# EPS of the variances added on GpSimd, ternary scales folded into copies, and the rounding offset taken off in ScalarE's evictions

## The chip, the cores and the metric

The kernel runs on the 8 cores of one Trainium2 chip. The batch of 32 is split over the cores, 4 samples each, and every core runs the same program; nothing is exchanged. The metric is the device time of the slowest core in microseconds.

## What is computed

Twelve sublayers act on x (32 x 128 tokens x 128 wide), four layers of attention, cross attention and feed-forward; each is followed by a layer norm of x plus the sublayer's result. The change touches three things in it: the layer norm, weights that are rounded to three values, and activations that are rounded to 8 bits. Cut to these (W of layer 1's attention are 24 blocks of 128 rows for q, k and v, and one for the output):

```python
x = (x + y - mean(x + y)) * rsqrt(var(x + y) + 1e-5)          # behind each of the 12 sublayers

def weight_quant(w):                       # ternary; the mean over one head's rows (l1a) or over all of w (l1f, l3f)
    scale = 1 / clip(mean(abs(w)), 1e-5)
    return clip(round(w * scale), -1, 1) / scale

def act_quant(x):                          # one scale for each token
    scale = 127 / clip(max(abs(x), -1), 1e-5)
    return clip(round(x * scale), -128, 127) / scale

# l1f: h = gelu(act_quant(layernorm(x)) @ W1.T + b1);  out = act_quant(layernorm(h)) @ W2.T + b2
# l3f: h = silu(act_quant(x) @ Wg.T) * (act_quant(x) @ Wu.T);  out = act_quant(h) @ Wd.T
```

## The kernel before

A stage is one sublayer: l0a, l0x, l0f, l1a, l1x, l1f, l2a, l2x, l2f, l3a, l3x, l3f (layer, and a for attention, x for cross attention, f for feed-forward). x stays in SBUF for the whole program as 4 tiles (t = 0 to 3) of 128 tokens by 128 features. Stages l0a, l0f, l2a and l2f work on two lanes of two tiles each; in l0x, l1a, l1x, l2x and l3a a lane takes its two tiles one after the other; in l1f, l3x and l3f each tile has a program of its own.

Every stage is written, for each engine and lane or tile, as a generator that yields between steps. The table ORDER holds, for each of TensorE, ScalarE, GpSimd and VectorE, the sequence in which these steps are put into the engine's instruction stream, so steps of different lanes and neighbouring stages stand between each other. In an engine's stream the order is fixed; a step that has to wait holds all behind it. Semaphores, one for each hand-over, tie the engines together. SyncE issues all DMAs: weights of a stage are loaded when the stage two before it is done on all engines.

**Norm** (class Norm, L1640 to L1683): VectorE takes moments (bn_stats, bn_aggr), adds EPS to the variance (L1660), GpSimd raises to the power -0.5 (L1676), and VectorE applies mean and reciprocal deviation (L1682, or L1665 and L1671 where there is a weight and a bias). There are 68 such norms of a tile or lane.

**Ternary weights of l1a** (`ternary_weights`): VectorE sums absolute values (L1536, L1537), scales each block of rows and adds ROUND = 12582912, which rounds to an integer (L1551), clips from above and takes ROUND off (L1555, L1556). ScalarE clips from below as relu(w + 1) (L1620, L1621), takes the one off and multiplies by the block's scale (L1627, 25 instructions). TensorE turns the 32 blocks (L1611), ScalarE copies them back (L1633). These steps, named `ternary` in ORDER, lie in the time of l0x and l0f. The rounding of the weights of l1f and l3f runs on GpSimd (L1576 to L1590).

**Queries of l1a**: ScalarE copies them from PSUM with the factor HD ** -0.5, 512 columns at a time (L1286).

**Rounded activations** (class TokenQuant): VectorE takes the largest absolute value, its scale and reciprocal (L1698 to L1702), multiplies and adds ROUND (L1706, f32), takes ROUND off into bf16 (L1710); TensorE turns the bf16 tile (L1760, L1767, L2286, L2295), ScalarE copies it out of PSUM. The factor that undoes both scales is a product on VectorE (L1808, L1827, L2329, L2339).

## Time and profile before

| | us |
|---|---|
| median of 3 runs | 508.14 (506.05 to 523.12) |
| profiled execution | 507.73 |
| its slowest core's span | 506.0 (the cores: 500.3 to 506.0) |
| busy: TensorE | 401.3 |
| busy: VectorE | 348.9 |
| busy: ScalarE | 240.6 |
| busy: GpSimd | 111.4 |

No engine is busy for the whole span, and shares over the whole span hide that the stages differ: in one ScalarE is full, in another TensorE or VectorE. The reading therefore goes by stretches of time, and within a stretch by which engine has no idle time and what the others wait for. TensorE's clock has two levels, and the trace gives the granted mean of a stretch as a share of the full one (1.00 is 2.4 GHz, 0.50 is 1.2 GHz).

### The profile page before, as it was taken

What the parts mean: (1) busy time and instruction counts of PE and PEld (TensorE: products, weight loads), DVE (VectorE), ACT (ScalarE), POOL (GpSimd) and SP (SyncE); (2) the same over time, 40 slices, a digit from 0 to 9 for tenths busy, and PEclk for the clock granted to TensorE, in tenths of its full rate; (3) what the DMA queues carried; (4) which work ended last, traced back from release to release, by engine and by line L of the source; (5) the groups of instructions that cost most, each with busy time, mean ns of one, the idle gap of its engine ahead of it and who ended that gap; (6) DMA issues with size and microseconds to landing.
All of it is one profiled execution on the core that took longest, in us unless ns stands there. A gap on an engine that the chain in (4) does not pass through costs nothing.

```text
span 506.0 us, 8473 instructions; the slowest of 8 cores (500.3 to 506.0 us)
## 1 busy us (share of the span) xinstructions
PE 401.3 (79%) x2920; PEld 318.9 (63%) x2920; DVE 348.9 (69%) x1060; ACT 240.6 (48%) x665; POOL 111.4 (22%) x151
## 2 busy tenths in 40 slices
...
GB/s 166 244 4 92 1 0 1 1 3 168 0 1 1 1 80 1 0 2 2 34 209 0 1 194 58 0 168 1 1 31 68 1 1 2 1 0 2 0 1 21
DMA packets 10128, 19.75 MB, mean 39 GB/s; under 512 B 2502, under 2 KB 6534, under 8 KB 9574
## 3 DMA queue, kind: packets, MB, share of 16 engines
...
## 4 chain that ended last, share of the span: by engine, by line
PE 53%; DVE 19%; ACT 12%; issue 9%; DMA 2%; POOL 2%; SPq 2%; POOLq 1%; DVEq 0%; ACTq 0%
PE bank L861 5%; PE bank L1126 4%; PE bank L849 4%; PE bank L850 4%; PE bank L1136 4%; PE bank L1238 4%; PE bank L1146 4%; ACT l2x_e L700 3%; PE bank L1167 3%; PE bank L1218 3%; PE bank L610 2%; ACT w_l1a_qkv L1627 2%; PE bank L1156 2%; PE bank L597 1%; ACT l0x_e L700 1%
## 5 line engine op out<-in xcount | busy, mean ns | idle before, releaser
L894 ACT ACTIVATE l2f_sg<-bank 128x256 f32<-128x256 f32 x32 | 11.8, 384 | 26.9 <-PE bank L850 26.9
L943 DVE TENSOR_TENSOR l2f_h<-l2f_sg,bank 128x256 f32<-128x256 f32 x32 | 12.9, 418 | 15.7 <-ACT l2f_sg L894 15.5
L849 PE MATMUL bank<-l2f_xT,l2f_w_l2f_w 128*128 128x256 f32 x64 | 20.4, 402 | 0.0
L850 PE MATMUL bank<-l2f_xT,l2f_w_l2f_w 128*128 128x256 f32 x64 | 20.0, 395 | 0.0
L1311 ACT ACTIVATE l1a_e<-bank,l1a_top 128x128 f32<-128x128 f32 x64 | 17.2, 409 | 4.8 <-DVE l1a_top L1406 4.8
L861 PEld LDWEIGHTS bank<-l2f_w_l2f_w,l2f_h 128*128 128x128 f32 x128 | 18.1, 196 | 1.7 <-DVE l2f_h L943 0.6
L861 PE MATMUL bank<-l2f_w_l2f_w,l2f_h 128*128 128x128 f32 x128 | 18.7, 280 | 0.3 <-DVE l2f_h L943 0.3
L700 ACT ACTIVATE l0x_e<-bank,l0x_top 128x77 f32<-128x77 f32 x64 | 14.9, 383 | 4.7 <-DVE l0x_top L737 4.6
L700 ACT ACTIVATE l2x_e<-l2x_e,l2x_top 128x77 f32<-128x77 f32 x64 | 16.6, 354 | 0.2 <-DVE l2x_top L737 0.2
L1406 DVE TENSOR_REDUCE l1a_top<-bank 128x4 f32<-128x512 f32 x16 | 10.4, 685 | 8.1 <-PE bank L1172 8.0
L1311 ACT ACTIVATE l1x_e<-bank,l1x_top 128x77 f32<-128x77 f32 x64 | 14.9, 358 | 2.2 <-DVE l1x_top L1406 2.2
L1408 DVE TENSOR_TENSOR l3a_w<-bank,w_const 128x512 f32<-128x512 f32 x16 | 10.0, 682 | 8.5 <-PE bank L1167 8.5
L527 POOL TENSOR_TENSOR l0x_kspread<-l0x_kT,w_const 128x1232 f32<-128x1232 f32 x4 | 9.6, 2399 | 27.3 <-ACT l0x_kT L679 27.3
L1218 PEld LDWEIGHTS bank<-l3a_v,l3a_w 128*128 128x128 f32 x128 | 14.7, 192 | 0.8 <-issue 0.8
L1218 PE MATMUL bank<-l3a_v,l3a_w 128*128 128x65 f32 x128 | 14.8, 274 | 0.1
L597 PE MATMUL bank<-l0x_kspread,l0x_q 128*128 128x462 f32 (+1 forms) x24 | 12.4, 605 | 2.4 <-DVE l0x_q L755 2.3
L1676 POOL TENSOR_TENSOR l1f_n_rstd<-l1f_n_ve,w_const 128x1 f32<-128x1 f32 x12 | 8.4, 696 | 26.5 <-DVE l1f_n_ve L1660 26.5
L610 PE MATMUL bank<-w_ident,l2x_e 128*77 128x128 f32 x64 | 11.4, 343 | 3.4 <-ACT l2x_e L700 3.1
L1676 POOL TENSOR_TENSOR l3a_n_rstd<-l3a_n_ve,w_const 128x1 f32<-128x1 f32 x4 | 2.2, 560 | 53.6 <-DVE l3a_n_ve L1660 53.6
L850 PEld LDWEIGHTS bank<-l2f_xT,l2f_w_l2f_w 128*128 128x128 f32 x64 | 12.7, 199 | 1.9
L1676 POOL TENSOR_TENSOR l3x_n_rstd<-l3x_n_ve,w_const 128x1 f32<-128x1 f32 x12 | 6.6, 553 | 32.0 <-DVE l3x_n_ve L1660 31.8
L1414 DVE TENSOR_REDUCE l1a_sums<-l1a_e 128x16 f32<-128x2048 f32 x4 | 9.1, 2285 | 5.8 <-ACT l1a_e L1311 5.8
...
## 6 DMA issues: line engine op xcount, KB each, us to landing
...
```

What stands on the lines that cost most here:

```text
L597: last = pe.matmul(out, q[:, p, :], kspread[:, p, h0:h1, :], start=True, stop=not masked)
L610: last = pe.transpose(bank[p][c][0:S2, j * T:(j + 1) * T], e[:, p, 4 * j + c, :], core.ident)
L700: last = act.activation(e[:, p, h, :], src, ACT.Exp, bias=top[:, p, h:h + 1])
L849: pe.matmul(pg(c, p)[0:m, :], wg, res.xT[:, p, :], start=True, stop=True)
L850: pe.matmul(pu(c, p)[0:m, :], wu, res.xT[:, p, :], start=True, stop=True).then_inc(hidden_done[p], 1)
L861: last = pe.matmul(ybank(y, p)[:, b * D:(b + 1) * D], h[:, p, c % buffers, b * T:(b + 1) * T], w, start=(k == 0 and b == 0), stop=(k == le ...
L1126: last = pe.matmul(bank[p][Q[half]][:, (c % 4) * T:(c % 4 + 1) * T], wq[:, c * 128:(c + 1) * 128], xT[:, p, :], start=True, stop=True)
L1136: last = pe.matmul(bank[p][KB[half]][:, (c % 4) * K:(c % 4 + 1) * K], wk[:, c * 128:(c + 1) * 128], src, start=True, stop=True)
L1146: pe.matmul(bank[p][V[half]][0:K, :], src, wv[:, half * 512:(half + 1) * 512], start=True, stop=True).then_inc(v_done, 1)
L1218: last = pe.matmul(bank[p][OB[c]][:, (h - h0) * (HD + 1):(h - h0 + 1) * (HD + 1)], w[:, p, place[h], :], v[:, p, h, :], start=True, stop=True)
L1238: last = pe.matmul(bank[p][Y][:, 0:D], (oT[:, p] if soft else oT)[:, c, :], wo[:, c, :], start=(c == 0), stop=(c == 7 and not bias_row))
L1311: last = act.activation(e[:, p, h, :], scores_in(p, c)[:, h - h0, :], ACT.Exp, bias=top[:, p, h:h + 1])
```

## The change

- **EPS.** The addition goes from VectorE (L1660) to GpSimd, right before the power (new L1677, L1679).
- **Ternary weights of l1a.** VectorE clips on both sides while the offset ROUND is still on, and takes it off the output weights together with a multiplication by their common scale. ScalarE's lift and rescale (L1620, L1621, L1627) are gone. TensorE turns q, k and v weights with the offset on, and ScalarE's copy back takes it off by a bias (`less_round`). The scales of q and k, with HD ** -0.5, are multiplied in where the queries are copied (four instructions of 128 columns for one of 512, L1288); the scales of v are multiplied in where the turned output weights are copied (eight of 128 columns for two of 512).
- **Rounded activations.** VectorE no longer takes ROUND off (L1710 is gone); TensorE turns the f32 tile with the offset on, and ScalarE's eviction takes it off by the bias, into bf16. The factors (L1808, L1827, L2329, L2339) go to GpSimd, as steps of their own.
- **Order.** ORDER is written anew on all four engines.

```diff
--- before.py
+++ after.py
...
     "scalar": """
-        l0a0*2 l0a1*2 l0x0 l0a0 l0a1 l0a0 l0a1 l0x1 l0a0*2 l0a1*2 l0x0 l0x1 l0x0*3 l0x1 l0x0*2 l0x1*2 l0x0*3
...
+        l0a0 l0a1 l0a0 l0a1 l0a0 l0a1 l0x0 l0a0*3 l0x1 l0a1 l0x0 l0a1*2 l0x1 l0x0*10 l0x1*8 l0x0 l0x1*2
...
             if soft:
                 for half in range(2):
                     act.wait_ge(q_done, count(t, 2, half))
+                    if kind == "window":
+                        for c in range(4 * half, 4 * half + 4):
+                            last = act.activation(whole[:, p, c, :], bank[p][Q[half]][:, (c % 4) * T:(c % 4 + 1) * T],
+                                                  ACT.Copy, scale=core.score_scale[:, c:c + 1])
+                        last.then_inc(q_ready, 1)
+                        continue
                     act.activation(whole[:, p, 4 * half:4 * half + 4, :].rearrange("p c t -> p (c t)"), bank[p][Q[half]][:, :],
                                    ACT.Copy, scale=HD ** -0.5).then_inc(q_ready, 1)
...
     core.rounded = core.sb("rounded", [P, k, 512], BF16)
     part, row_scale, row_inv = core.sb("row_part", [P, nb + 1]), core.sb("row_scale", [P, nb + 1]), core.sb("row_inv", [P, nb + 1])
-    row_less, lifted, scaled = core.sb("row_less", [P, nb + 1]), core.nc.alloc_semaphore("ternary_lifted"), core.nc.alloc_semaphore("ternary_scaled")
...
         dve.wait_ge(step, 2)
-        dve.reciprocal(row_inv[:, :], row_scale[:, :])
-        dve.tensor_scalar(row_less[:, :], row_scale[:, :], -1.0, None, ALU.mult).then_inc(step, 1)
+        dve.reciprocal(row_inv[:, :], row_scale[:, :]).then_inc(step, 1)
         yield
         dve.wait_ge(step, 3)
         for j, w in enumerate(rows):
             if j and j % 6 == 0:
                 yield
-            last = dve.tensor_scalar(w, w, row_inv[:, j:j + 1], ROUND, ALU.mult, ALU.add)
-        last.then_inc(step, 1)
+            dve.tensor_scalar(w, w, row_inv[:, j:j + 1], ROUND, ALU.mult, ALU.add)
+        dve.scalar_tensor_tensor(core.score_scale[:, :], row_scale[:, 0:8], HD ** -0.5, row_scale[:, 8:16], ALU.mult, ALU.mult
+                                 ).then_inc(step, 1)
         yield
         dve.wait_ge(step, 4)
-        dve.tensor_scalar(w_qkv[:, :, :], w_qkv[:, :, :], ROUND + 1, -ROUND, ALU.min, ALU.add)
-        dve.tensor_scalar(w_out[:, :], w_out[:, :], ROUND + 1, -ROUND, ALU.min, ALU.add).then_inc(step, 1)
+
+        dve.tensor_scalar(w_out[:, :], w_out[:, :], ROUND + 1, ROUND - 1, ALU.min, ALU.max).then_inc(clipped, 1)
+        dve.tensor_scalar(w_qkv[:, :, :], w_qkv[:, :, :], ROUND + 1, ROUND - 1, ALU.min, ALU.max)
+        dve.wait_ge(clipped, 1)
+        dve.tensor_scalar(w_out[:, :], w_out[:, :], -ROUND, row_scale[:, nb:nb + 1], ALU.add, ALU.mult).then_inc(step, 1)
         yield
...
+        pe.wait_ge(step, 5)
         for n in range(8):
             yield
...
             last.then_inc(turned, 1)
 
     def scalar(act):
-
-
-        yield
-        act.wait_ge(core.filled, 1)
-        act.wait_ge(step, 5)
-        act.activation(w_qkv[:, :, :], w_qkv[:, :, :], ACT.Relu, bias=core.ones_sq[:, 0:1])
-        act.activation(w_out[:, :], w_out[:, :], ACT.Relu, bias=core.ones_sq[:, 0:1]).then_inc(lifted, 1)
-        yield
-        act.wait_ge(lifted, 1)
-        for j, w in enumerate(rows):
-            if j and j % 6 == 0:
-                yield
-            last = act.activation(w, w, ACT.Identity, scale=row_scale[:, j:j + 1], bias=row_less[:, j:j + 1])
-        last.then_inc(scaled, 1)
         for n in range(8):
             yield
             act.wait_ge(turned, n + 1)
-            dst = w_qkv[:, 4 * n:4 * (n + 1), :].rearrange("p c d -> p (c d)") if n < 6 else w_out[:, 512 * (n - 6):512 * (n - 5)]
-            act.activation(dst, core.bank[n % 2][3][:, :], ACT.Copy).then_inc(core.ternary_turned, 1)
+            if n < 6:
+                act.activation(w_qkv[:, 4 * n:4 * (n + 1), :].rearrange("p c d -> p (c d)"), core.bank[n % 2][3][:, :],
+                               ACT.Identity, bias=core.less_round[:, 0:1]).then_inc(core.ternary_turned, 1)
+                continue
+
+            for j in range(4):
+                c = 4 * (n - 6) + j
+                last = act.activation(w_out[:, 128 * c:128 * (c + 1)], core.bank[n % 2][3][:, 128 * j:128 * (j + 1)],
+                                      ACT.Copy, scale=row_scale[:, 16 + c:17 + c])
+            last.then_inc(core.ternary_turned, 1)
...
         last.then_inc(self.var_ready, 1)
-        dve.wait_ge(self.var_ready, n)
-        dve.tensor_scalar(self.ve[:, p, :], self.mv[:, p, :, 1], EPS, None, ALU.add).then_inc(self.eps_added, 1)
 
     def dve_centre(self, dve, p, n, dst, src, w):
...
 
     def pool_rstd(self, pool, p, n):
+        pool.wait_ge(self.var_ready, n)
+        pool.tensor_scalar(self.ve[:, p, :], self.mv[:, p, :, 1], EPS, None, ALU.add).then_inc(self.eps_added, 1)
         pool.wait_ge(self.eps_added, n)
...
 
-    def integers(self, dve, t, n):
-        dve.wait_ge(self.rounded, n)
-        dve.tensor_scalar(self.q[:, t], self.t[:, t], -ROUND, None, ALU.add).then_inc(self.ready, 1)
 
 
...
         yield
+        pool.wait_ge(q1.back_ready, n)
+        pool.tensor_scalar(f1[:, t, :], q1.back[:, t, :], mean[:, 0:1], None, ALU.mult).then_inc(f1_ready, 1)
...
         n2.pool_rstd(pool, t, n)
+        yield
+        pool.wait_ge(q2.back_ready, n)
+        pool.tensor_scalar(f2[:, t, :], q2.back[:, t, :], mean[:, 1:2], None, ALU.mult).then_inc(f2_ready, 1)
...
             pe.wait_ge(sum_ready, n - LANES)
-        pe.wait_ge(q1.ready, n)
-        pe.transpose(bank[t][:, :].bitcast(BF16)[:, 0:T], q1.q[:, t, 0, :], core.identb[:, :]).then_inc(a_turned, 1)
+        pe.wait_ge(q1.rounded, n)
+        pe.transpose(bank[t][:, 0:T], q1.t[:, t, 0, :], core.ident).then_inc(a_turned, 1)
         yield
         pe.wait_ge(aT_ready, n)
         pe.matmul(bank[t][:, :], aT[:, t, :], w1[:, :], start=True, stop=True).then_inc(h_done, 1)
         yield
-        pe.wait_ge(q2.ready, n)
+        pe.wait_ge(q2.rounded, n)
         for c in range(C):
-            last = pe.transpose(bank[t][:, :].bitcast(BF16)[:, c * T:(c + 1) * T], q2.q[:, t, 0, c * 128:(c + 1) * 128],
-                                core.identb[:, :])
...
         act.wait_ge(a_turned, n)
-        act.activation(aT[:, t, :], bank[t][:, :].bitcast(BF16)[:, 0:T], ACT.Copy).then_inc(aT_ready, 1)
+        act.activation(aT[:, t, :], bank[t][:, 0:T], ACT.Identity, bias=core.less_round[:, 0:1]).then_inc(aT_ready, 1)
         yield
         act.wait_ge(h_biased, n)
         act.activation(u[:, t, 0, :], h[:, t, 0, :], ACT.Gelu).then_inc(gelu_ready, 1)
         yield
         act.wait_ge(h_turned, n)
-        act.activation(hT[:, t, :], bank[t][:, :].bitcast(BF16)[:, 0:C * T], ACT.Copy).then_inc(hT_ready, 1)
+        act.activation(hT[:, t, :], bank[t][:, :], ACT.Identity, bias=core.less_round[:, 0:1]).then_inc(hT_ready, 1)
 
     @st.on("vector", B)
...
-        q1.integers(dve, t, n)
-        dve.tensor_scalar(f1[:, t, :], q1.back[:, t, :], mean[:, 0:1], None, ALU.mult).then_inc(f1_ready, 1)
...
     def _(pool, t):
         yield
+        pool.wait_ge(q1.back_ready, t + 1)
+        pool.tensor_scalar(f[:, t, 0:2], mean[:, 0:2], q1.back[:, t, 0:1], None, ALU.mult).then_inc(f_ready, 1)
+        yield
+        pool.wait_ge(q2.back_ready, t + 1)
+        pool.tensor_scalar(f[:, t, 2:3], q2.back[:, t, :], mean[:, 2:3], None, ALU.mult).then_inc(f2_ready, 1)
+        yield
...
         yield
         q1.round(dve, t, n, x_t)
-        q1.integers(dve, t, n)
-        dve.tensor_scalar(f[:, t, 0:2], mean[:, 0:2], q1.back[:, t, 0:1], None, ALU.mult).then_inc(f_ready, 1)
-        yield
+        yield
+        dve.wait_ge(f_ready, n)
         dve.wait_ge(silu_ready, n)
```

What the new table does can be seen at three places. On ScalarE, in the middle of l0x (the names l0x_ are that stage's, w_l1a_ the ternary weights), before:

```order
L1620 ACTIVATE w_l1a_qkv<-w_l1a_qkv,ones_sq 128x3072
L1621 ACTIVATE w_l1a_out<-w_l1a_out,ones_sq 128x1024
L683 ACTIVATE l0x_xT<-bank 128x128
L686 ACTIVATE l0x_v_raw<-bank 77x128
L715 ACTIVATE l0x_rT<-bank 128x128
L720 ACTIVATE l0x_y<-bank 128x128
L700 ACTIVATE l0x_e<-bank,l0x_top 128x77 x16
L1627 ACTIVATE w_l1a_qkv<-w_l1a_qkv,row_less,row_scale 128x128 x6
L720 ACTIVATE l0x_y<-bank 128x128
L700 ACTIVATE l0x_e<-bank,l0x_top 128x77 x6
```

and after, from the same tile's copies on:

```order
L683 ACTIVATE l0x_xT<-bank 128x128
L686 ACTIVATE l0x_v_raw<-bank 77x128
L715 ACTIVATE l0x_rT<-bank 128x128
L700 ACTIVATE l0x_e<-bank,l0x_top 128x77 x16
L708 ACTIVATE l0x_eT<-bank 77x512
L720 ACTIVATE l0x_y<-bank 128x128
L700 ACTIVATE l0x_e<-bank,l0x_top 128x77 x6
L708 ACTIVATE l0x_eT<-bank 77x512 x3
```

No step of the ternary weights is left between the exponentials. On VectorE, where l0x takes its first maxima of scores (l0x_top) and the weights of l1a are scaled, before:

```order
L334 TENSOR_SCALAR w_x<-l0a_r,l0a_res_mv,l0a_res_rstd 128x128 x2
L1551 TENSOR_SCALAR w_l1a_qkv<-w_l1a_qkv,row_inv 128x128 x6
L737 TENSOR_REDUCE l0x_top<-bank 128x6
L1551 TENSOR_SCALAR w_l1a_qkv<-w_l1a_qkv,row_inv 128x128 x6
L737 TENSOR_REDUCE l0x_top<-bank 128x6
```

and after:

```order
L737 TENSOR_REDUCE l0x_top<-bank 128x6
L334 TENSOR_SCALAR w_x<-l0a_r,l0a_res_mv,l0a_res_rstd 128x128 x2
L755 TENSOR_SCALAR l0x_q<-bank,w_cols 128x128
L737 TENSOR_REDUCE l0x_top<-bank 128x6
L737 TENSOR_REDUCE l0x_top<-bank 128x4
L1546 TENSOR_SCALAR row_scale<-row_part 128x24
L1547 TENSOR_SCALAR row_scale<-row_part 128x1
L1550 RECIPROCAL row_inv<-row_scale 128x25
L737 TENSOR_REDUCE l0x_top<-bank 128x6
L1556 TENSOR_SCALAR w_l1a_qkv<-w_l1a_qkv,row_inv 128x128 x6
```

Four maxima stand ahead of the first six scalings. On VectorE, near the end of the program (l3f), before:

```order
L1706 TENSOR_SCALAR l3f_q_t<-l3f_h,l3f_q_scale 128x512
L1710 TENSOR_SCALAR l3f_q_q<-l3f_q_t 128x512
L2339 TENSOR_SCALAR l3f_f<-l3f_q_back,mean 128x1
L1706 TENSOR_SCALAR l3f_q_t<-l3f_h,l3f_q_scale 128x512
L1710 TENSOR_SCALAR l3f_q_q<-l3f_q_t 128x512
L2339 TENSOR_SCALAR l3f_f<-l3f_q_back,mean 128x1
L2343 SCALAR_TENSOR_TENSOR l3f_r<-bank,l3f_f,w_x 128x128
L1653 BN_STATS l3f_n_bn<-l3f_r 128x6
L1657 BN_AGGR l3f_n_mv<-l3f_n_bn 128x2
L1660 TENSOR_SCALAR l3f_n_ve<-l3f_n_mv 128x1
```

and after:

```order
L1709 TENSOR_SCALAR l3f_q_t<-l3f_h,l3f_q_scale 128x512 x2
L2346 SCALAR_TENSOR_TENSOR l3f_r<-bank,l3f_f,w_x 128x128
L1656 BN_STATS l3f_n_bn<-l3f_r 128x6
L1660 BN_AGGR l3f_n_mv<-l3f_n_bn 128x2
L2337 SCALAR_TENSOR_TENSOR l3f_h<-bank,l3f_f,l3f_sg 128x512
```

The two rounded tiles follow each other with nothing between, the addition of EPS is gone, and the last tile's product of gate and up now stands behind the first tile's moments.

## Rows read from the trace of the kernel before

**Rows 1.** Stretches of the span (from:to us): length, busy time (and instructions) by engine, granted clock, DMA

```profile
48.00:60.00 12.00, 11.42 (x95) 6.87 (x94) 10.17 (x20) 10.99 (x32) 5.37 (x6) 1.00 0.01 1
60.00:68.00 8.00, 4.36 (x50) 2.97 (x49) 6.04 (x14) 8.00 (x30) 0.56 (x1) 0.79 0.00 0
68.00:80.00 12.00, 7.23 (x56) 5.24 (x55) 4.47 (x14) 10.88 (x27) 1.97 (x4) 0.64 0.00 0
80.00:92.00 12.00, 11.41 (x41) 9.85 (x42) 5.43 (x32) 5.58 (x9) 0.03 (x1) 0.50 0.00 1
...
111.00:178.00 67.00, 64.23 (x585) 51.40 (x585) 41.02 (x86) 42.82 (x115) 22.90 (x28) 1.00 0.09 33
...
226.00:250.00 24.00, 14.21 (x141) 11.14 (x137) 22.15 (x70) 11.07 (x27) 7.23 (x12) 0.98 0.01 4
...
428.00:468.00 40.00, 28.22 (x168) 22.24 (x166) 36.98 (x153) 13.55 (x48) 4.38 (x8) 0.96 0.00 1
...
484.00:500.00 16.00, 8.11 (x41) 3.46 (x39) 14.97 (x53) 5.71 (x10) 1.18 (x3) 0.50 0.00 1
```

The busy columns are TensorE's matmuls, its weight loads, VectorE, ScalarE, GpSimd.

**Rows 2.** The chain of waits in l0x: start us, us, engine and what

```profile
51.36 2.86 ACT w_l1a_qkv L1620
54.22 1.04 ACT w_l1a_out L1621
...
59.44 2.29 ACT w_l1a_qkv L1627 x6
...
78.37 0.68 PE bank L311 x2
```

**Rows 3.** Groups of instructions, ScalarE's rescale of the output weights

```profile
L1627 ACT ACTIVATE w_l1a_out<-w_l1a_out,row_less,row_scale 128x1024 f32<-128x1024 f32 x1 | 1.2, 1240 | 0.0
```

**Rows 4.** VectorE's instructions in order of time, ahead of the exponentials

```profile
35.51 1.26 DVE L1551 TENSOR_SCALAR w_l1a_qkv<-w_l1a_qkv,row_inv 128x128 f32<-128x128 f32 x6
```

**Rows 5.** ScalarE in l1a: the queries' group, and exponentials in the chain of waits

```profile
L1286 ACT ACTIVATE l1a_qT<-bank 128x512 f32<-128x512 f32 x8 | 4.8, 600 | 4.4 <-PE bank L1126 4.3
...
163.61 3.18 ACT l1a_e L1311 x12
```

**Rows 6.** VectorE's instructions in order of time, l3f

```profile
495.80 0.47 DVE L1706 TENSOR_SCALAR l3f_q_t<-l3f_h,l3f_q_scale 128x512 f32<-128x512 f32 x1
496.31 0.43 DVE L1710 TENSOR_SCALAR l3f_q_q<-l3f_q_t 128x512 bf16<-128x512 f32 x1
496.65 0.21 DVE L2339 TENSOR_SCALAR l3f_f<-l3f_q_back,mean 128x1 f32<-128x1 f32 x1
496.77 0.48 DVE L1706 TENSOR_SCALAR l3f_q_t<-l3f_h,l3f_q_scale 128x512 f32<-128x512 f32 x1
...
489.34 0.23 DVE L1710 TENSOR_SCALAR l3f_q_q<-l3f_q_t 128x128 bf16<-128x128 f32 x1
```

**Rows 7.** TensorE's turns at half clock, in order of time: f32, then bf16

```profile
88.20 1.09 PE L1611 MATMUL bank<-w_ident,w_l1a_qkv 128*128 128x128 f32 x4
...
497.77 0.61 PE L2295 MATMUL bank<-identb,l3f_q_q 128*128 128x128 bf16 x4 [0.31 <-DVE l3f_q_q L1710]
```

**Rows 8.** Groups of ScalarE's 128x128 evictions with two columns, and with none

```profile
L1277 ACT ACTIVATE l1x_xT<-bank,w_cols 128x128 f32<-128x128 f32 x4 | 1.8, 460 | 6.1 <-PE bank L1116 6.1
...
L1344 ACT ACTIVATE l1x_y<-bank 128x128 f32<-128x128 f32 x4 | 1.1, 276 | 4.4 <-PE bank L2397 4.3
```

**Rows 9.** A norm in order of time, one held, and two groups of GpSimd

```profile
501.23 0.15 DVE L1660 TENSOR_SCALAR l3f_n_ve<-l3f_n_mv 128x1 f32<-128x1 f32 x1
501.30 0.34 DVE L1682 TENSOR_SCALAR w_x<-l3f_r,l3f_n_mv,l3f_n_rstd 128x128 f32<-128x128 f32 x1
501.46 0.58 POOL L1676 TENSOR_TENSOR l3f_n_rstd<-l3f_n_ve,w_const 128x1 f32<-128x1 f32 x1 [0.96 <-DVE l3f_n_ve L1660]
...
232.47 0.98 POOL L1676 TENSOR_TENSOR l1f_n_rstd<-l1f_n_ve,w_const 128x1 f32<-128x1 f32 x1 [0.40 <-DVE l1f_n_ve L1660]
...
L2624 POOL MEMSET const-float32-0.0<- 128x1 f32 x1 | 0.1, 104 | 0.2 <-issue 0.2
L537 POOL TENSOR_TENSOR l0x_v<-l0x_v_raw,w_wide 77x128 f32<-77x128 f32 x4 | 1.8, 450 | 2.4 <-ACT l0x_v_raw L686 2.2 <-issue 0.3
```

More of the change, by code:

```diff
@@ new lines @@
+        l0a0*2 l0x0 l0a1 l0x1 l0a1 l0a0 l0a1 l0a0*3 l0x0 l0a1 l0x0 l0a1*2 l0x0 l0x1 l0x0 l0x1 l0x0*2 l0x1*2
+        l0x0 l0x1 l0x0*6 l0x1*2 l0x0*5 l0x1*4 l0x0 l0x1*2 l0x0 l0x1*4 l0x0*2 l0x1*2 l0x0 l0x1 l0x0*7 l0x1*8
+        l0f0 l0x1*2 l0f0*4 l0f1*2 ternary*2 l0f1 l0f0*2 l0f1*2 l0f0*2 l0f1*2 l0f0*2 ternary l0f1*2 ternary
+        l0f0*2 ternary*4 l0f1*2 ternary l1a0 l0f1*2 l1a0*2 l1a1 l1a0 l1a1*2 l1a0 l1a1 l1a0*2 l1a1 l1a0*3
+        l1a1*2 l1a0*2 l1a1 l1a0 l1a1*2 l1a0*3 l1a1*2 l1a0*2 l1a1 l1a0 l1a1*5 l1a0*2 l1a1 l1a0*3 l1a1*4 l1a0*5
@@ new lines @@
+    "gpsimd": """
+        l0x0*5 l0x1 l0a0*2 l0a1*2 l0x0*2 l0x1*2 l0x0 l0x1 l0x0*3 l0x1 l0x0*2 l0x1*4 ternary*3 l0f0*2 l1a0*2
+        l1a1*2 l0f1*2 l1a0*2 ternary l1a1*2 l1a0 l1x0 l1a1 ternary*2 l1x1 ternary l1a0 l1a1 l1x0 l1x1 l1a0*2
+        l1a1*2 l1x0 ternary l1x0 ternary*4 l1x1*2 ternary*3 l1x0 l1f0 l1x0 l1f0*2 l1x1 l1f1*3 l1x1 l1f0 l1f1
+        l1x0*2 l1f2 l1f0 l1x1*2 l1f2 l1f1 l1f3 l1f2 l1f0*2 l1f2 l1f1*2 l1f3*2 l2x0*2 l1f3 l1f2 l2x0 l1f3 l2x0
+        l1f2*2 l1f3*2 l2a0*2 l2x0 l2x1 l2x0 l2a1*2 l2x0*2 l2x1*2 l2x0 l2x1 l2x0 l2x1 l2x0 l2x1 l2x0*2 l2x1*3
+        l3a0 l3a1 l2f0*2 l2f1*2 l3a0 l3a1 l3x0 l3x3 l3x2 l3a0*2 l3x0 l3a1*2 l3x1 l3x0 l3x1 l3x2 l3x3 l3x0
+        l3x1 l3x0 l3x2 l3x3 l3x1 l3x0*2 l3x2 l3x1*2 l3x3 l3x2*2 l3f0 l3f1 l3x3*2 l3f0 l3f2 l3f3 l3f0*2 l3f1
+        l3f2 l3f3 l3f1*2 l3f2*2 l3f3*2""",
@@ L1764, in _ @@
         yield
-        pe.wait_ge(q2.ready, n)
+        pe.wait_ge(q2.rounded, n)
         for c in range(C):
-            last = pe.transpose(bank[t][:, :].bitcast(BF16)[:, c * T:(c + 1) * T], q2.q[:, t, 0, c * 128:(c + 1) * 128],
-                                core.identb[:, :])
+            last = pe.transpose(bank[t][:, c * T:(c + 1) * T], q2.t[:, t, 0, c * 128:(c + 1) * 128], core.ident)
         last.then_inc(h_turned, 1)
@@ L1825, in _ @@
         q2.round(dve, t, n, u[:, t])
-        q2.integers(dve, t, n)
-        dve.tensor_scalar(f2[:, t, :], q2.back[:, t, :], mean[:, 1:2], None, ALU.mult).then_inc(f2_ready, 1)
         yield
@@ L2291, in _ @@
         yield
-        pe.wait_ge(q2.ready, n)
+        pe.wait_ge(q2.rounded, n)
         for c in range(C):
-            last = pe.transpose(gates[t][:, :].bitcast(BF16)[:, c * T:(c + 1) * T], q2.q[:, t, 0, c * 128:(c + 1) * 128],
-                                core.identb[:, :])
+            last = pe.transpose(gates[t][:, c * T:(c + 1) * T], q2.t[:, t, 0, c * 128:(c + 1) * 128], core.ident)
         last.then_inc(h_turned, 1)
@@ L2308, in _ @@
         act.wait_ge(a_turned, n)
-        act.activation(aT[:, t, :], gates[t][:, :].bitcast(BF16)[:, 0:T], ACT.Copy).then_inc(aT_ready, 1)
+        act.activation(aT[:, t, :], gates[t][:, 0:T], ACT.Identity, bias=core.less_round[:, 0:1]).then_inc(aT_ready, 1)
         yield
```

122 lines of the change are left out of this document (54 added, 68 removed).

## The prediction, written before the changed kernel ran

> **What bounds the kernel now.** I read the stretches first: busy time of each engine in pieces of the span, with TensorE's granted clock [rows 1]. From 48 to 60 us TensorE (11.42 of 12) and ScalarE (10.99) are both full; from 60 to 68 us ScalarE is busy the whole time and TensorE 4.36 of 8; from 68 to 80 us ScalarE 10.88 of 12 and TensorE 7.23. This is the masked cross attention l0x. Behind it, 80 to 92 us, TensorE is full again but at 0.50 of its clock (1.2 GHz). From 111 to 178 us (windowed attention l1a) TensorE has 64.2 of 67 us. From 226 to 250 us (end of l1x, l1f), from 428 to 468 us (l3x) and from 484 to 500 us (l3f) it is VectorE: 22.15 of 24, 36.98 of 40, 14.97 of 16.
>
> Next comes the chain of waits. It runs through ScalarE in l0x, and a good part of that is the ternary weights of l1a: the lift by one, 2.86 and 1.04 us, and four groups of six rescales of 2.3 us each, of which the first is shown, until TensorE turns x for the next stage at 78.37 us [rows 2]. Last come single instructions, for prices.
>
> The profiled execution took 507.7 us (span 506.0); the median of the runs is 508.1, so the sum holds for either.
>
> **The change part by part.**
>
> A. Ternary weights on ScalarE. Removed are lift and rescale: 2.86 + 1.04, 4 x 2.3 on the chain [rows 2] and the wide rescale of the output weights, 1.24 [rows 3]: 14.3 us. All but the lift, so 10.4 us, lies behind 59 us. What takes over is TensorE: its 4.36 us at a clock of 0.79 and 7.23 at 0.64 [rows 1] are 3.4 + 4.6 = 8.1 us of work at full clock, so l0x cannot end before 60 + 8.1 = 68.1 instead of 78.4: at most 10.3 us. Every exponential still has to pass VectorE, TensorE and ScalarE in turn, so I take 9.0, with ends 5 (half of what lies behind 59 us is filled by such waits) and 12 (some of the lift's 3.9 us comes back too).
>
> B. VectorE ahead of the first exponentials. Six row scalings (1.26 us) stand before the first maximum of the scores, six more before the second [rows 4]; in the new order the first maxima come ahead of them. Ends 0 and 2.5 us; I take 1.0, as the matmul of the scores is just as late.
>
> C. The clock behind l0x. At the full clock (2.4 GHz) the 11.41 us of TensorE from 80 to 92 us would be 5.7 [rows 1], if TensorE is no longer idle before them. Against it the five sums of absolute weights now stand on VectorE inside the expert stage. Ends 0 and 5.7; I take 1.0, near the lower end, as table loads and routing lie in that stretch too.
>
> D. Queries of l1a. A copy of 128x512 with one scale (600 ns) becomes four of 128x128, each with a column of scales; such instructions with one column take 3.18 / 12 = 0.265 us each in a row [rows 5]. So 1.06 for 0.60, 8 times, is 3.7 us more of ScalarE; the eight narrow copies of the turned output weights for two wide ones add 0.9. TensorE is the full engine there [rows 1] and works on the other lane meanwhile. If that cover fails, all 4.6 are paid; ends 0 and 4.6, I take 1.5, for the first task of the stage has no cover.
>
> E. Rounded activations in l1f and l3f. In l3f one token costs VectorE the subtraction of the offset and the factor: from 496.31 to 496.77 us, 0.46, and about 0.05 of waiting for the rounding before [rows 6]: 0.5. The narrow one is 0.23 and the factor's 0.12: 0.35. Four tokens: 3.4 us in l3f, 3.4 in l1f. VectorE is busy 94% and 92% in these stretches [rows 1], but at their ends a single token's latency counts, and there TensorE now turns f32 and not bf16. At half clock four bf16 turns take 0.61 us, four f32 turns 1.09 [rows 7]: 0.48 more for each of the last tokens. ScalarE's eviction gets a bias column: a 128x128 eviction takes 460 ns with two columns and 276 with none [rows 8], so 0.09 for one; some 20 such evictions, of which I count five on the path. The Trainium skill, page "ScalarE: Activation LUTs", section "What ACT_TABLE_LOAD costs", says the same in general: each column operand adds about 93 ns, which the two rows bear out. I take 2.5 for each stage, ends 0 and 3.9.
>
> F. EPS on GpSimd, VectorE's side. 68 additions leave VectorE. One costs it 0.07 us when the next instruction does not wait (501.23 to 501.30 [rows 9]) and up to 0.29, with the wait for the variance. In the three stretches of VectorE lie about 40, so 2.8 to 11.6; half of them are followed by an instruction that waits for the variance anyway. I take 3.0, ends 1 and 6.
>
> G. EPS on GpSimd, GpSimd's side. Before, 0.15 + 0.08 us pass from the start of the addition to that of the power. No addition of one column on GpSimd is in the trace; from below stands its memset of one column, 104 ns, from above its 77x128 product, 450 ns [rows 9]. I take 0.25, nearer the memset by the number of elements, and 0.1 for the hand-overs: a standard deviation comes 0.1 us later, at the upper end 0.3. And GpSimd can be held: the same power that takes 0.58 us alone took 0.98 at 232.47 us, with a two-input operation of VectorE beside it [rows 9]. That 0.4 can now fall on the addition too. Some ten norms have nothing beside them that could cover it; they cost 10 x (0.1 + 0.1) = 2.0 us, ends 0 and 7. The factors moved to GpSimd have the turn, the eviction and a matmul to hide behind: nothing.
>
> Sum: -9.0 - 1.0 - 1.0 + 1.5 - 5.0 - 3.0 + 2.0 = -15.5 us, so 507.7 - 15.5 = 492.2 us.
>
> The four engines' order is written anew throughout, also in stages that compute the same. No row prices that; I leave 4 us to either side for it.
>
> **The rivals.**
>
> R1, the gain of l0x is smaller. For it: up to 60 us TensorE is as full as ScalarE [rows 1], and the chain only names the one that was last. Then A is 5, B and C nothing, E and F half: 5 + 4 - 1.5 - 2.0 = 5.5 us faster, 502.2. Against: from 60 to 80 us TensorE works 11.6 of 20 us.
>
> R2, TensorE stays warm. If the shorter l0x has no gap in which the clock falls, C is 5.7 and A 10.3: 492.2 - 4.7 - 1.3 = 486.2. For it: TensorE's clock is 1.00 up to 60 us and falls in the stretch where it waits for ScalarE [rows 1]. Against: VectorE's and ScalarE's own work for the routing remains.
>
> R3, the changed order eats the gain in stages where nothing was removed, such as the queries' copies standing before the keys' and the exponentials on ScalarE: D at 4.6, G at 5 and 4 us of order leave 5.4: 502.3, or with the smaller A of R1 506.3.
>
> R4, GpSimd becomes the wait: slower than before. Its place is the norms of l1f (12), l3x (16) and l3f (4), with VectorE full beside them. Each addition takes the 0.45 of the product row and is held 0.4 by VectorE, against 0.23 before: 0.62, and 0.07 for the second hand-over [rows 9]: 0.69 each, 32 x 0.69 = 22.1 us. Without G the sum is -17.5, so this decides from 26 norms on; with 32 it is 507.7 + 4.6 = 512.3. Against: four tokens run beside each other in l3x, and other work stands between a norm's variance and its use in most places. The Trainium skill, page "SBUF — State Buffer", the section on which engines contend, has a rule for it: GpSimd and a VectorE instruction with two SBUF inputs share one port pair, held for the whole instruction, so the later one waits it out. The 0.98 beside 0.58 agrees; by that rule a norm whose centring follows at once would be late each time, as in this rival.
>
> R5, the change does not do what it says: ScalarE's passes return elsewhere. The order of the new kernel has no such pass ahead of the expert stage, and VectorE has one more over the output weights (0.7 us); I give it nothing.
>
> **How the numbers follow.** The forecast has 0.52 (its own range 486 to 499), R2 0.13, R1 0.17, R3 0.12, R4 0.06. I predict 492.2 us. Eight times in ten: from 484, below which only R2 with more from E and F leads, to 504, which holds R1 and most of R3. A change of 2% is about what a measurement of this kernel tells from none; it lies at 497.6 and 517.9 us. Of the forecast's chance 0.45 lies below 497.6, of R2's all, of R1's and R3's 0.04: 0.62 faster. Slower by over 2% needs R4 with far more than 32 norms: 0.02. The rest, 0.36, is the same.
>
> **What would show it.** A: TensorE turns x for l0f at 67 to 71 us. C: clock above 0.5 in the 12 us behind it. D: TensorE still over 90% busy in l1a, which lasts about 68 us from its first turn. E and F: the last 20 us, from the end of l3x, 2 to 4 us shorter. G: from a variance to its power 0.1 to 0.3 us more. Wrong it would be if l0x ended later than 74 us, or if VectorE's idle time before instructions that wait for a standard deviation grew by more than 10 us in total.

## The result, and the profile after

The changed kernel takes 0.9547 of the time of the kernel before (95% interval 0.9437 to 0.9658), 4.5% less, about 23 us of 508. Its profiled execution took 488.3 us (before 507.7) with a span of 486.5 us; the cores' spans go from 478.5 to 486.5. Every execution of e9 below (511.5 to 515.5 us) had cores that ran at a lower clock throughout, so it is read from the four that did not in its profiled one, and e9 to e12, beside which the kernel before took 527 us and not 508, are compared by their own times.

Lines of the changed kernel's page: busy time of the engines (share of the span, instructions), then TensorE's granted clock in 40 slices.

```profile
PE 402.5 (83%) x2920; PEld 317.6 (65%) x2920; DVE 331.6 (68%) x962; ACT 230.5 (47%) x666; POOL 132.9 (27%) x235
...
PEclk9669955999999999999755989999999999989655
```

VectorE lost 17.3 us of work, ScalarE 10.1; GpSimd has 21.5 us more. TensorE's is nearly the same (402.5, before 401.3).

All eight cores run the same program, and the time is that of the slowest. So I took the same events in both traces on each core (mostly TensorE's first or last product of a stage's input with its weights) and of each stretch the median over the cores. Such times are worked out from the trace's lists of instructions:

| stretch, us | before | changed | |
|---|---|---|---|
| start to first query of l0x | 29.9 | 29.1 | -0.8 |
| l0x, to the gate of l0f | 48.1 | 39.4 | -8.7 |
| l0f, to the first query of l1a | 32.7 | 30.0 | -2.7 |
| l1a | 65.9 | 65.9 | 0 |
| l1x, to its last query | 39.5 | 40.3 | +0.8 |
| from there to l1f's last token | 55.9 | 51.0 | -4.9 |
| from there to the router of l2f | 50.7 | 49.5 | -1.2 |
| l2f | 45.7 | 43.9 | -1.8 |
| l3a and l3x, to its last query | 70.0 | 69.1 | -0.9 |
| from there to the end | 65.1 | 62.1 | -3.0 |
| in this, l3f from its first maximum | 25.9 | 22.7 | -3.2 |

Stretches of the changed kernel's slowest core, columns as in [rows 1]: the second half of l0x, the first part of l0f, and l1a.

```profile
48.00:60.00 12.00, 9.03 (x93) 5.46 (x85) 10.20 (x22) 9.27 (x38) 2.57 (x7) 1.00 0.00 1
60.00:69.00 9.00, 7.92 (x56) 5.82 (x56) 4.00 (x12) 4.64 (x15) 2.45 (x6) 0.54 0.00 0
69.00:80.00 11.00, 9.45 (x33) 7.71 (x34) 7.35 (x29) 5.43 (x8) 0.79 (x2) 0.50 0.00 1
...
100.00:165.00 65.00, 61.21 (x556) 49.19 (x555) 38.19 (x76) 45.78 (x140) 21.90 (x34) 1.00 0.09 34
```

ScalarE is no longer full from 60 us on (4.64 of 9 us, before 8.00 of 8). But on this core the clock is at its lower level (0.54, 0.50) in l0f, as before. The same two stretches on core 3 of the same execution:

```profile
60.00:69.00 9.00, 7.61 (x63) 6.12 (x63) 4.91 (x16) 5.83 (x16) 2.46 (x6) 0.81 0.00 0
69.00:80.00 11.00, 8.35 (x53) 6.92 (x52) 9.88 (x46) 7.86 (x12) 0.79 (x2) 1.00 0.01 2
```

Here TensorE gets the full clock (1.00) from 69 us on and does 53 matmuls in 11 us instead of 33. Seven cores look like this one, and l0f takes them 29.9 to 30.0 us; core 5 takes 34.4, which is 1.7 more than the median core before. So the same instructions differ by 4.4 us by the clock alone, and core 5 is the one that sets the time.

The other lines that answer to the rows before, all of the changed kernel: TensorE's last turns in l0x; the queries of l1a [rows 5]; a norm [rows 9]; the group of additions of EPS; turns and eviction of l3f at half clock [rows 7, 8].

```profile
67.49 0.69 PE L311 MATMUL bank<-w_ident,w_x 128*128 128x128 f32 x2
...
104.54 2.17 ACT L1288 ACTIVATE l1a_qT<-bank,score_scale 128x128 f32<-128x128 f32 x8 [1.25 <-PE bank L1126]
...
482.98 0.18 DVE L1660 BATCH_NORM_AGGREGATE l3f_n_mv<-l3f_n_bn 128x2 f32<-128x6 f32 x1
483.25 0.22 POOL L1677 TENSOR_SCALAR l3f_n_ve<-l3f_n_mv 128x1 f32<-128x1 f32 x1 [0.51 <-DVE l3f_n_mv L1660]
483.55 0.57 POOL L1679 TENSOR_TENSOR l3f_n_rstd<-l3f_n_ve,w_const 128x1 f32<-128x1 f32 x1
...
L1677 POOL TENSOR_SCALAR l3x_n_ve<-l3x_n_mv x12: 221/222/230, 420.9 to 462.0; 128x1 f32<-128x1 f32 x12
L1677 POOL TENSOR_SCALAR l1f_n_ve<-l1f_n_mv x12: 222/280/779, 207.3 to 259.7; 128x1 f32<-128x1 f32 x12
...
479.65 1.12 PE L2302 MATMUL bank<-w_ident,l3f_q_t 128*128 128x128 f32 x4 [0.23 <-DVE l3f_q_t L1709]
480.81 0.69 ACT L2322 ACTIVATE l3f_hT<-bank,less_round 128x512 bf16<-128x512 f32 x1 [2.04 <-PE bank L2302]
```

TensorE turns x for l0f at 67.49 us, where it did at 78.37. Eight query copies take 2.17 us in a row, 0.27 each. An addition of one column takes GpSimd 222 ns (shortest/median/longest in the group's row), but up to 779 in l1f.

### The profile page after: what moved, and what is told of

Same layout as the page of the kernel before. It is cut to its first block, busy times and chain, and to the rows that moved or that the text cites. A ratio compares the mean times of both kernels' runs of the same rounds, so it can differ in the third digit from the quotient of the medians.

```text
span 486.5 us, 8464 instructions; the slowest of 8 cores (478.5 to 486.5 us)
## 1 busy us (share of the span) xinstructions
PE 402.5 (83%) x2920; PEld 317.6 (65%) x2920; DVE 331.6 (68%) x962; ACT 230.5 (47%) x666; POOL 132.9 (27%) x235
## 4 chain that ended last, share of the span: by engine, by line
PE 61%; DVE 18%; ACT 12%; issue 5%; SPq 1%; DMA 1%; DVEq 1%; POOL 1%; POOLq 0%; ACTq 0%
PE bank L861 5%; PE bank L1136 4%; PE bank L1146 4%; PE bank L1126 4%; PE bank L1238 4%; PE bank L849 4%; PE bank L850 4%; PE bank L1167 3%; PE bank L597 3%; PE bank L1218 3%; PE bank L610 2%; ACT l1a_e L1317 2%; PE bank L1156 2%; ACT l0x_e L700 1%; SPq L2428 1%
## 5 line engine op out<-in xcount | busy, mean ns | idle before, releaser
L849 PE MATMUL bank<-l2f_xT,l2f_w_l2f_w 128*128 128x256 f32 x64 | 19.4, 384 | 0.1
L850 PE MATMUL bank<-l2f_xT,l2f_w_l2f_w 128*128 128x256 f32 x64 | 19.0, 379 | 0.0
L1677 POOL TENSOR_SCALAR l3a_n_ve<-l3a_n_mv 128x1 f32<-128x1 f32 x4 | 0.9, 224 | 53.0 <-DVE l3a_n_mv L1660 53.0
L700 ACT ACTIVATE l0x_e<-bank,l0x_top 128x77 f32<-128x77 f32 x64 | 14.3, 355 | 0.8 <-DVE l0x_top L737 0.8
L1309 ACT ACTIVATE l3a_v<-bank 128x512 f32<-128x512 f32 x8 | 4.7, 598 | 20.4 <-PE bank L1146 20.4
L527 POOL TENSOR_TENSOR l2x_kspread<-l2x_kT,w_const 128x1232 f32<-128x1232 f32 x4 | 9.0, 2260 | 15.8 <-ACT l2x_kT L679 15.8
L1677 POOL TENSOR_SCALAR l2f_res_ve<-l2f_res_mv 128x2 f32<-128x2 f32 x2 | 0.5, 232 | 44.0 <-DVE l2f_res_mv L1660 44.0
L1428 DVE TENSOR_TENSOR l1a_oT<-bank,l1a_oT 128x512 f32<-128x512 f32 x8 | 5.5, 689 | 9.3 <-ACT l1a_oT L1335 8.7
```

The source lines that it names most:

```text
L527: pool.tensor_tensor(kspread[:, p], kT[:, p, :].unsqueeze(1).to_broadcast([P, HEADS, S2]), core.mask_h8.unsqueeze(2).to_broadcast([P, HEAD ...
L700: last = act.activation(e[:, p, h, :], src, ACT.Exp, bias=top[:, p, h:h + 1])
L849: pe.matmul(pg(c, p)[0:m, :], wg, res.xT[:, p, :], start=True, stop=True)
L850: pe.matmul(pu(c, p)[0:m, :], wu, res.xT[:, p, :], start=True, stop=True).then_inc(hidden_done[p], 1)
```

## The experiments

The stretches above say where 23 us went, but not to which part: l1f to l2a, l2f and the first stretches were in no term, and the order of all four engines is new. Two theories. **Parts**: each part gives about what its term says, whatever the order. **Fit**: the parts and the new order need each other. A rival within both: **clock**, that the large pieces are TensorE's clock and not work removed. (Some expectations speak of 7 us in l2a and l2x. That is the time from l2a's first query to l2f's router, 70.4 us before and 63.4 changed. But l2a's first query comes 20 us ahead of l1f's last token before, and 14 changed, so only 1.2 us of it are left in the table.)

### e1: EPS on VectorE again, in the new order

```diff
         last.then_inc(self.var_ready, 1)
+        dve.wait_ge(self.var_ready, n)
+        dve.tensor_scalar(self.ve[:, p, :], self.mv[:, p, :, 1], EPS, None, ALU.add).then_inc(self.eps_added, 1)
...
     def pool_rstd(self, pool, p, n):
-        pool.wait_ge(self.var_ready, n)
-        pool.tensor_scalar(self.ve[:, p, :], self.mv[:, p, :, 1], EPS, None, ALU.add).then_inc(self.eps_added, 1)
```

> The changed kernel with one thing undone: EPS is added on VectorE again, behind each bn_aggr, in the changed order. The changed kernel takes about 485 us in its fast runs. By the prediction's terms F and G (-3.0 and +2.0) it loses 1 us: 486. If the move of EPS is what made the stages l2a and l2x shorter (the two traces differ there by some 7 us that no term had), it takes 492 or more, and the loss lies in l2a and l2x. If GpSimd's addition costs more than VectorE's saves (G near its upper end), it is faster: 481 to 483.

Measured: ratio 0.9739 (0.9691 to 0.9786), about 495 us. The change of EPS is worth nearly 10 us in the new order, where terms F and G had 1. The loss is not in l2a and l2x (62.5 us from l2a's first query to l2f's router): l1f takes 51.7 (+0.7), and the last stretch 69.3 to 69.9 on all eight cores instead of 62.1.

### e2: EPS on GpSimd, in the old order

The mirror of e1's diff, on the kernel before.

> The kernel before with one thing done: EPS is added on GpSimd, in the old order. By F and G: 1 us faster, about 507 against 508. If EPS made l2a and l2x shorter: 500 to 502, and the gain is in those stages. If the new order is what made them shorter, this kernel shows none of it, and its time from the first query of l2a to the first router matmul of l2f stays as before (70.1 us by the median core).

Measured: 0.997 (0.9951 to 0.9989), 1.5 us faster; l1f 55.1 (-0.8), the last stretch 64.3 (-0.8). So F and G together are about right in the old order (-1.0 predicted), and ten times too small in the new one. That speaks for fit, or for clock: e8 and e11 tell how much of the ten it is.

### e3: the new order alone

The old instructions; each engine's list of words in `ORDER` is the old one up to its first word of l1a, the new one behind.

> The kernel before, every instruction kept, with the new order of the four engines from the first word of l1a (or a later stage) on; ahead of that the old order. If the new order made l2a and l2x shorter: 7 to 8 us faster, 500 to 501 us, with l2a's first to last query going from 23.0 to about 17.5 us. If it was the move of EPS or the shorter instruction lists: 506 to 510, and l2a as before.

Measured: 1.0122 (1.0086 to 1.0157), 6 us slower. l1f gets longer (57.8 instead of 55.9), and the last stretch takes 71.8, in place of 65.1. In sum the order by itself is a loss. But some of the changed kernel's gains are the order's alone: l2f takes 43.9 us and l3a with l3x 69.2, as there, and from l2a's first query to l2f's router it is 66.9, half of the way from 70.4 to 63.4.

### e4: ScalarE's passes left out, in the old order

```diff
-        pe.wait_ge(scaled, 1)
+        pe.wait_ge(step, 5)
...
-        act.activation(w_qkv[:, :, :], w_qkv[:, :, :], ACT.Relu, bias=core.ones_sq[:, 0:1])
-        act.activation(w_out[:, :], w_out[:, :], ACT.Relu, bias=core.ones_sq[:, 0:1]).then_inc(lifted, 1)
...
-            last = act.activation(w, w, ACT.Identity, scale=row_scale[:, j:j + 1], bias=row_less[:, j:j + 1])
```

> The kernel before in its old order with ScalarE's lift and rescale of the ternary weights left out (these passes of the computation are missing). It prices term A by itself. By A: the cross attention l0x ends 9 us earlier, about 499 us in all. By the rival of a smaller gain: 5 us, 503. If the new order of l0x is part of what the changed kernel gained there (8.9 us by the median core), this kernel gains less than 8.9 in l0x; if the passes are all, as much.

Measured: 0.9898 (0.9867 to 0.993), 5.2 us faster; l0x takes 43.9 us, 4.2 less. With 14.3 us off ScalarE, only 4.2 come out in l0x, below the lower end of term A (5), and 5.2 in all, the size of rival R1.

### e5: the new code in the old order

The changed kernel with the old words in `ORDER`. GpSimd's 16 new steps had no place in it; where I put them could add to its time.

> The changed kernel's instructions, all of them, in the old order of the four engines (the new steps of GpSimd, the factors of l1f, stand each ahead of the step that followed them; the last ones, of l3f, as in the new order). If the parts bring the gain by themselves, as the prediction's sum has it: 485 to 492 us. If the gain needs parts and order together: l0x takes some 44 us as with the passes left out alone (39.4 with the new order), l2a to l2f as before (70 us, not 63), and the whole is 497 to 502 us.

Measured: 1.0103 (1.0061 to 1.0145), 5 us slower than before. l0x 47.4, l0f 34.2, l1f 56.9, l3f 25.9: hardly any of the gains is there. Both of my forecasts were wrong, fit's too. One of the losses can be read off VectorE and GpSimd in order of time, core 1:

```profile
42.20 2.27 POOL L529 TENSOR_TENSOR l0x_kspread<-l0x_kT,w_const 128x1232 f32<-128x1232 f32 x1 [8.40 <-ACT l0x_kT L681]
42.23 2.26 DVE L1559 SCALAR_TENSOR_TENSOR score_scale<-row_scale 128x8 f32<-128x8 f32 x1
44.41 1.01 DVE L739 TENSOR_REDUCE l0x_top<-bank 128x6 f32<-128x462 f32 x2
```

The product of two scales, 8 columns, takes VectorE 2.26 us, until GpSimd's product ends; maxima of scores stand behind it. In the new order it takes 0.15 us, at 49.4 us, with no such neighbour. On two cores of this run the two products miss each other. Core 6:

```profile
42.87 0.16 DVE L1559 SCALAR_TENSOR_TENSOR score_scale<-row_scale 128x8 f32<-128x8 f32 x1
42.94 0.63 DVE L739 TENSOR_REDUCE l0x_top<-bank 128x6 f32<-128x462 f32 x1
```

On cores 6 and 7, where it takes 0.16 us, l0x takes 44.0 and 44.6 us; on the other six it takes 2.26 or 2.27, and l0x 46.8 to 48.8. So this wait goes with some 3 us of l0x, and without it l0x has the 44 us of fit's forecast. The two cores are not earlier in the end, though: their spans are 504.7 and 503.3 us, the others' 501.8 to 508.4.

### e6, e7: the subtraction, and the factors, on VectorE again

Both on the changed kernel. e6, repeated for both stages and both operands:

```diff
+        q1.integers(dve, t, n)
...
-        pe.transpose(bank[t][:, 0:T], q1.t[:, t, 0, :], core.ident).then_inc(a_turned, 1)
+        pe.transpose(bank[t][:, :].bitcast(BF16)[:, 0:T], q1.q[:, t, 0, :], core.identb[:, :]).then_inc(a_turned, 1)
```

and e7:

```diff
-        pool.tensor_scalar(f1[:, t, :], q1.back[:, t, :], mean[:, 0:1], None, ALU.mult).then_inc(f1_ready, 1)
...
+        dve.tensor_scalar(f1[:, t, :], q1.back[:, t, :], mean[:, 0:1], None, ALU.mult).then_inc(f1_ready, 1)
```

> The changed kernel, in the new order, with the subtraction of the rounding offset on VectorE again (8 instructions, bf16 turns on TensorE, evictions without a bias); the factors stay on GpSimd. By term E nearly all of its 5 us comes back, half in l1f and half behind l3x: 489 to 490 us. If l1f has slack there: 485 to 487. If a clock that falls earlier multiplies it, as where EPS went back to VectorE: 492 or more, with the loss from the last query of l3x to the end.

> The changed kernel, in the new order, with the products of the activations' scales (8 narrow ones) on VectorE again and the rest as changed. By term E 8 x 0.12, about 1 us: 486. If GpSimd's share of them stood in the way of its additions of EPS: no slower, or faster, 484. If the new order has no room for them on VectorE: over 488.

Measured: e6 0.9686 (0.9644 to 0.9727), 7 us slower than the changed kernel; e7 0.959 (0.9559 to 0.9622), about 2 us slower, within the two intervals. e6's stages: l1f 52.7 (+1.7), l3f 24.7 (+2.0); the stretch behind l1f takes 47.9 in place of 49.5. But its last stretch takes 65.0 to 65.2 us on four cores and 70.3 to 70.4 on the four others: 3 us of work, and 5.3 of something that only half of the cores have. e7's: l1f 51.1 (+0.1), the stretch behind it 50.6 (+1.1), l3f 23.1 (+0.4).

### e8: the queries in one copy each

```diff
-                    if kind == "window":
-                        for c in range(4 * half, 4 * half + 4):
-                            last = act.activation(whole[:, p, c, :], bank[p][Q[half]][:, (c % 4) * T:(c % 4 + 1) * T],
-                                                  ACT.Copy, scale=core.score_scale[:, c:c + 1])
-                        last.then_inc(q_ready, 1)
-                        continue
```

> The changed kernel with the queries of l1a copied by one instruction of 128x512 with one scale, as before, in place of four of 128x128 (the scales of the ternary weights are then missing from the scores). By term D 1.5 us faster than the changed kernel, and at most 4.6: 480.5 to 484. If TensorE covers the copies whole: 485, and the stage l1a takes the same 65.9 us.

Measured: l1a 65.9 us, as with the narrow copies: term D is nothing. Yet the kernel takes 0.9684 (0.9662 to 0.9706), 7 us more than the changed one, with less work. The cores tell: the last stretch is 61.9 to 63.3 us on six of them and 68.2 on cores 1 and 3. Core 0, then core 1, the same instructions and nearly the same time of day:

```profile
440.00:445.00 5.00, 4.22 (x22) 3.15 (x23) 4.62 (x20) 2.87 (x8) 1.46 (x4) 1.00 0.00 0
445.00:450.00 5.00, 3.07 (x19) 2.00 (x17) 3.48 (x12) 1.14 (x5) 1.79 (x5) 1.00 0.00 0
450.00:455.00 5.00, 3.56 (x14) 2.04 (x13) 4.02 (x16) 1.49 (x6) 3.15 (x8) 0.71 0.01 2
```

```profile
440.00:445.00 5.00, 3.70 (x17) 2.57 (x16) 4.58 (x21) 2.77 (x7) 0.79 (x2) 0.83 0.00 0
445.00:450.00 5.00, 4.53 (x18) 3.06 (x16) 2.76 (x11) 1.04 (x4) 0.79 (x2) 0.50 0.00 0
450.00:455.00 5.00, 3.91 (x12) 2.61 (x11) 2.38 (x10) 0.45 (x3) 0.79 (x2) 0.50 0.00 0
```

On core 1 the clock falls to 0.50 in l3x about 9 us earlier. TensorE is then the busy engine (4.53 of 5) and VectorE waits for it (2.76 of 5 busy, not 3.48). This costs 6.2 us: 68.2 against 62.0. It is one event per core, and the slowest core sets the time, so one core that falls early is enough. In e1 all eight did, in e6 four, in the changed kernel's profiled execution none. In e3 the clock of core 0 (67.1 us) is up until 34 us behind the last query, that of core 1 (72.9 us) until 23, so 5.8 us of e3's loss are this event. The 5.3 us of e6 and most of e1's 7.6 are it too. The 7 us of e8 are therefore no price of its wide copies. In two executions of the changed kernel itself (491.2 and 492.9 us) the slowest core took 488.7 and 490.2 us, as e8's does (489.2 to 490.0); whether by this event, no trace shows.

### e9: the passes left out, with the new order of l0a, l0x and l0f

> The kernel before with ScalarE's lift and rescale left out (as in the run of the passes alone), and besides with the new order of the engines up to the first word of l1a, the old order behind. The passes alone gave 4.2 us in l0x (48.1 to 43.9), the changed kernel takes 39.4. If the rest of it is the order (the five sums of absolute weights, 3 us of VectorE, out of l0x; first maxima ahead): l0x 39 to 40 us, TensorE's clock mostly stays up behind it, l0f 30 and not 32.7, the whole 496 to 498. If other parts of the changed code are needed for it: l0x 42 to 44 and the whole 500 to 503.

Measured on cores 0 to 3: l0x 38.9 to 40.2 us, l0f 29.6, 29.6, 31.7 and 32.3, their spans 489.1 to 492.1 where the kernel before has 500.3 to 504.1: 11 to 12 us less. The changed kernel's 39.4 is all there, though the rest of the code is old. So l0x's 8.7 us are 4.2 for the passes and, with the passes gone, 4.5 for the order around them; that order with the passes kept was not run. The clock behind l0x comes with both: with the passes alone left out (e4), l0f still takes 32.7 us on the median core, and 30.6 on two of eight. About half of the 23 us is thus in this kernel.

### e10: the sums of absolute weights back in l0x

Two of VectorE's words in `ORDER` moved forward:

```diff
-        ternary l0x0*2 l0x1 l0x0 l0x1*3 l0x0*2 l0x1 ternary l0x1 l0x0 l0x1 l0x0 l0x1*2 l0x0*2 l0x1*2
-        l0f0*2 l0x1*2 ternary l0f0*2
+        ternary l0x0*2 l0x1 l0x0 l0x1*3 l0x0*2 ternary l0x1 ternary l0x1 l0x0
```

> The changed kernel with one step of VectorE moved back: the five sums of absolute weights (5 reductions, 3 us) stand inside l0x again, where the old order had them, instead of in l0f. If they were on the path there: l0x 42 to 42.5 us instead of 39.4, and if TensorE's clock then falls behind it as before, l0f 32 to 34 instead of 30: 488 to 492 in all. If VectorE has room for them: 485 and l0x as it is.

Measured: 484.4 us (481.9 to 491.3), no slower. l0x takes 40.6 (+1.2), l0f 29.3 (-0.7). My idea of what the order gives in l0x falls for the most part: the sums are 1.2 of its 4.5 us, and l0f gives back more than half of that. Which other moves bring the rest was not tried.

### e11, e12: more work for TensorE in l3x, on e1 and on the changed kernel

```diff
+        pe.transpose(self.area(t, 0), self.q[:, t, :], self.core.ident)
         pe.transpose(self.area(t, 0), self.q[:, t, :], self.core.ident).then_inc(self.q_turned, 1)
...
-        for u in range(2):
+        for u in (0, 1, 0, 1):
```

> The changed kernel with EPS on VectorE again (it took 495 us, with 69.7 us from the last query of l3x to the end and the clock down from 48 us before the end), and besides in l3x the turn of the queries and the two matmuls of 128x256 of every head block issued twice, 24 matmuls more on TensorE, the same result. If the early fall of TensorE's clock is what made that stretch 70 and not 62 us, and more work keeps the clock up: 63 to 67 us there, 489 to 492 in all, although TensorE does more. If it is VectorE's eleven additions and order that cost, or if the clock falls all the same: 70 us or more, 495 to 500.

> The changed kernel with the same doubled matmuls in l3x. If the added work keeps the clock up longer on every core: 61 to 62 us in the stretch on all cores (now 61.9 to 63.8) and at most 485. If the doubled matmuls lie on the path: 0.3 to 0.6 us each of 8 times, up to 4 us more, 486 to 489.

Measured: e11 493.4 us, last stretch 68.4 on the median core (e1: 494.5 and 69.7); e12 491.4, last stretch 67.7 (the changed kernel: 62.1). The traces have 40 matmuls more (2960 for 2920), not 24: 8 turns and 32 of 128x256. The clock, on core 1 of e1 and then on core 3 of e11:

```profile
439.60:444.60 5.00, 3.49 (x18) 2.54 (x17) 4.61 (x21) 2.74 (x7) 0.55 (x1) 0.88 0.02 5
444.60:449.60 5.00, 4.53 (x17) 3.20 (x16) 3.08 (x12) 1.08 (x5) 0.48 (x1) 0.50 0.00 0
```

```profile
443.10:448.10 5.00, 4.18 (x22) 3.20 (x22) 4.13 (x17) 2.77 (x7) 0.55 (x1) 1.00 0.00 0
448.10:453.10 5.00, 4.02 (x24) 3.06 (x23) 3.31 (x13) 0.77 (x3) 1.09 (x2) 1.00 0.00 0
453.10:458.10 5.00, 3.59 (x19) 2.02 (x18) 4.06 (x17) 1.81 (x7) 1.22 (x3) 0.94 0.00 0
```

In all these kernels the clock dips right behind the last query of l3x. Then, on all cores of e11 and e12, it stays at 1.00 until 38 to 39 us behind that query, where e1's falls after 23. The same doubled matmuls make the last stretch 5.6 us longer on the changed kernel, and on e1, where the clock had fallen early, 1.3 us shorter. So extra work held the clock, and this gave back about 7 us (5.6 + 1.3), close to the 6.2 of e8, but it cost as much, and 1.2 us more ahead of the last query. With the clock held in both, EPS on VectorE costs 0.7 us in the last stretch (68.4 against 67.7) and about 2.0 in all (493.4 against 491.4, with runs that overlap): so of e1's nearly 10 us, most is the clock. Neither kernel beats the changed one. My 63 to 67 us for e11 was too low, and both of my forecasts for e12 (at most 489) too, because I had the price of the work too small.

## Why the prediction was right in its size, and where it was not

The forecast was 492.2 us, the range 484 to 504; measured are 0.9547 of 508, 485 us, and 488.3 in the profiled execution. Direction and range held, in part by luck, as errors in the sum cancel. Rival R2 named 486.2 us, and that is luck too: it had 10.3 for A and 5.7 for C, where 4.2 and 2.7 were measured.

- **A and B** (-10.0 for l0x): -8.7. TensorE turned x at 67.5 us, inside 67 to 71, near its bound of 68.1. But A put it down to the passes alone: they give 4.2 (e4), below its lower end of 5. The other 4.5 are the order (e9), of which B had 1.0.
- **C** (-1.0, the clock behind l0x): -2.7, mis-sized. I took it near its lower end. On seven cores the clock was back at its full level ahead of l0f, which is nearly rival R2's mechanism, though it did fall for a while in l0x (0.81 on core 3 from 60 to 69 us). That is worth 4.4 us against core 5, where it stayed low, and where the sign "clock above 0.5 behind l0x" failed. Whether it rises differs by core within one execution, which no term allowed for.
- **D** (+1.5): 0. The price of a copy was right (0.27 for 0.265), the cover held (TensorE 61.2 of 65 us busy).
- **E** (-5.0): of the right size in l3f, 2.0 for the subtraction and 0.4 for the factors (e6, e7) where 2.5 stood; in l1f 1.7 and 0.1, but with the subtraction back the stretch behind l1f gives nearly as much back, so little of l1f's half reaches the end. The 1.12 us for four f32 turns was as estimated.
- **F and G** (-3.0 and +2.0): the addition's 222 ns and 0.12 us more from variance to power (0.27 to 0.39) were as estimated. The net of -1.0 holds in the old order (-1.5, e2). In the new one it is nearly -10 (e1), of which 6 to 7 are the event of the clock in l3x, and about 2 are left where the clock is held (e11 against e12). This is the step that failed most: the terms priced VectorE's and GpSimd's time, and not what it does to TensorE's clock.
- **"No row prices that; I leave 4 us to either side"**: the order. It is not noise of either sign on top of a sum. The order alone, from l1a on, costs 6 us (e3), the code alone costs 5 (e5), and both together gain 23. Part of these two losses are single events: the early fall of the clock in e3 (5.8), the wait of VectorE in l0x in e5 (some 3). Without them fit still holds: from l1a's first query to the end the median core takes 392.9 us before, 394.7 with the code alone, 381.6 with both, and the three cores of e3 whose clock stayed up take 394.7 to 394.8. Parts does not hold. The exceptions are the front of the program, where the new order and the passes give their 11 to 12 us with the rest of the code old (e9), and l2f, l3a and l3x, where the order alone gives 2.7 (e3).
- **R4** (GpSimd becomes the wait): no. The waits of VectorE for a standard deviation are 8.9 us in total, before 6.9. The addition was held in l1f at times (779 ns against 222), not one after the other.

What stays open: why the clock falls early on some cores and not on others, with the same instructions; which moves of the order bring l0x's 4.5 us; and how l1f gets from 55.9 to 51.0, when undoing any one part returns 0.1 to 1.7 and the order alone makes it longer. e5's size hangs in part on where I put GpSimd's new steps. The executions of a kernel differ by which cores have the events of the clock, so a difference of 2 us between two kernels, such as e7's, is not settled.
